# Three dense steps before the attention stage, in other scratch, with types and first dense rows loaded ahead of the table stores

### What does this kernel compute?

```python
edge_index = jnp.stack([src, dst])
x = _layernorm(x + _L0_gnn_ref(x, src, dst, edge_weight, W, b, gamma, beta))           # GCN convolution, batch norm, relu
x = _layernorm(x + _L1_gnn_ref(x, weight, w_comp, self_loop, A1, A2, rel_emb, src, dst, edge_type))  # attention over typed edges
x = _layernorm(x + _L2_gnn_ref(x, edge_index, edge_weight))                            # three propagation steps
x = _layernorm(x + _L3_gnn_ref(x, edge_index, edge_weight1, attr_3, attr_5, W))        # equivariant messages
```

### What was edited?

EARLY goes from 2 to 3; the number of dense steps stays 40, and O3 has seven woven steps in place of eight. The early steps' scratch moves from `wide` into the gathered rows' tile P, which is not read between B and O1; O1's gathers wait until the early rows are stored. SyncE issues the first dense load and the first types ahead of B's table stores. ScalarE takes the first transposed dense rows out during B's last pair, builds the first one-hot rows ahead of the dense steps, copies R's first transposed rows ahead of the third step's first square and takes half of R's first projection in the middle of that step. TensorE makes R's first transposes and projections behind the third step's product instead of behind the whole step.

```diff
@@ -45,7 +45,7 @@
 DW = DK * D
 
 
-EARLY = 2
+EARLY = 3
 DFIRST = {"R": 0, "O1": EARLY, "O2": EARLY + 1 + PAIRS, "O3": EARLY + 2 + 2 * PAIRS}
 ZW = 4 + 2 * D
 SRC, DST = 4, 4 + D
@@ -124,7 +124,12 @@
         left = planes[:, PLANES * BLOCK:PLANES * BLOCK + 7 * PAIRS * PT].rearrange("p (k c t) -> p k c t", k=7, t=PT)
         ta, tb, tm, own = left[:, 0:2], left[:, 2:4], left[:, 4:6], left[:, 6]
         wide = sb("wide", [128, WIDE])
-        dxt, dq, do_ = (wide[:, k * DW:(k + 1) * DW] for k in range(3))
+        dense_late = tuple(wide[:, k * DW:(k + 1) * DW] for k in range(3))
+        dense_early = tuple(planes[:, k * DW:(k + 1) * DW] for k in range(3))
+
+        def scratch(k):
+
+            return dense_early if isinstance(k, int) and k < EARLY else dense_late
         dx = sb("dx", [128, DW])[:, :]
         cgs = wide[0:D, 0:6 * D * SH].rearrange("p (k f n) -> p k f n", k=6, f=D)
         bs2 = wide[0:D, 6 * D * SH:7 * D * SH].rearrange("p (f n) -> p f n", n=SH)
@@ -396,7 +401,7 @@
 
             def dense_store(k):
                 hold(sp, d_set, k + 1)
-                sp.dma_start(dense_rows(out, k), do_).then_inc(d_out, 16)
+                sp.dma_start(dense_rows(out, k), scratch(k)[2]).then_inc(d_out, 16)
 
             def dense_load(k):
                 hold(sp, d_y, k)
@@ -406,7 +411,6 @@
                 for j in range(RING):
                     c = RING * r + j
                     store_table("B", tab_b, c, j, chunk(Z, c, DST))
-            rounds(sp, b_round)
 
             def load_types(c):
                 n = min(PAIR, E - c * PAIR) if isinstance(c, int) else PAIR
@@ -422,11 +426,12 @@
                     if not (isinstance(c, int) and c < 3):
                         store_table("R", tab_r, c - 3, 1 - j, chunk(Z, c - 3, DST))
             dense_load(0)
+            sp.wait_ge(gram_done, 1)
+            load_types(0)
+            rounds(sp, b_round)
             for k in dense_alone("R"):
                 dense_load(k + 1)
                 dense_store(k)
-            sp.wait_ge(d_out, 16 * EARLY)
-            load_types(0)
             for r in range(ROUNDS):
                 r_round(r)
             for c in (PAIRS - 3, PAIRS - 2, PAIRS - 1):
@@ -553,6 +558,7 @@
                 if c:
                     scale_r(c - 1)
             scale_r(PAIRS - 2)
+            pool.wait_ge(d_out, 16 * EARLY)
             for name, prev, table in (("O1", "R", tab_r), ("O2", "O1", tab_o1), ("O3", "O2", tab_o2)):
                 for q in range(2):
                     pool.wait_ge(tabled[prev][q], 16 * PAIRS // 2)
@@ -654,11 +660,12 @@
                         leave_b(c + 1)
                     if not last(c + 2):
                         fetch_b(c + 2)
+                    if last(c + 1):
+                        dense_turned(0)
                     root("B", c)
-            rounds(act, b_round)
-
 
             def dense_turned(k):
+                dxt = scratch(k)[0]
                 hold(act, d_turned, k + 1)
                 hold(act, d_prod, k)
                 copy(dxt[:, 0:512], bank[0][:, :])
@@ -666,27 +673,36 @@
 
             def dense_square1(k):
                 hold(act, d_c1, k + 1)
-                nc.scalar.activation(dq, db, ACT.Square).then_inc(d_q1, 1)
-
-            def dense(k):
+                nc.scalar.activation(scratch(k)[1], db, ACT.Square).then_inc(d_q1, 1)
+
+            def dense_middle(k):
 
 
                 hold(act, d_v1, k + 1)
                 nc.scalar.activation(dstd[:, :], dvar[:, :], ACT.Sqrt, bias=eps[:, 1:2], scale=(1.0 + EPS) / D).then_inc(d_s1, 1)
                 hold(act, d_x2, k + 1)
-                nc.scalar.activation(dq, da, ACT.Relu, scale=1.0 - ALPHA).then_inc(d_relu, 1)
+                nc.scalar.activation(scratch(k)[1], da, ACT.Relu, scale=1.0 - ALPHA).then_inc(d_relu, 1)
                 if not final(k) and not (isinstance(k, int) and k == EARLY - 1):
                     dense_turned(k + 1)
+
+            def dense_again(k):
                 hold(act, d_c2, k + 1)
-                nc.scalar.activation(dq, da, ACT.Square).then_inc(d_q2, 1)
+                nc.scalar.activation(scratch(k)[1], da, ACT.Square).then_inc(d_q2, 1)
                 hold(act, d_v2, k + 1)
                 nc.scalar.activation(dstd[:, :], dvar[:, :], ACT.Sqrt, bias=eps[:, 1:2], scale=(1.0 + EPS) / D).then_inc(d_s2, 1)
 
-            dense_turned(0)
-            for k in dense_alone("R"):
-                dense_square1(k)
-                dense(k)
-            act.wait_ge(d_out, 16 * EARLY)
+            def dense(k):
+                dense_middle(k)
+                dense_again(k)
+            rounds(act, b_round)
+
+            def take_q(c, j, h):
+                hold(act, q_set, 2 * c + h + 1)
+                for b, lo, hi in ((bank[2], 0, 4), (bank[3], 4, TILES)):
+                    q = b[:, 0:(hi - lo) * QW].rearrange("p (t w) -> p t w", w=QW)
+                    copy(cur[:, j, TILES * h + lo:TILES * h + hi], q[:, :, 0:D])
+                    op = copy(qs[:, TILES * h + lo:TILES * h + hi], q[:, :, D:])
+                op.then_inc(q_out, 1)
 
             def fetch_r(c, j):
                 for h in range(2):
@@ -694,12 +710,7 @@
                     evacuate("R", 2 * c + h, h, 2 * D)
                     if h == 0:
                         hold(act, q_used, c)
-                    hold(act, q_set, 2 * c + h + 1)
-                    for b, lo, hi in ((bank[2], 0, 4), (bank[3], 4, TILES)):
-                        q = b[:, 0:(hi - lo) * QW].rearrange("p (t w) -> p t w", w=QW)
-                        copy(cur[:, j, TILES * h + lo:TILES * h + hi], q[:, :, 0:D])
-                        op = copy(qs[:, TILES * h + lo:TILES * h + hi], q[:, :, D:])
-                    op.then_inc(q_out, 1)
+                    take_q(c, j, h)
 
             def squash(c):
                 hold(act, dot_set, c + 1)
@@ -718,8 +729,24 @@
                 for h in range(2):
                     op = nc.scalar.activation(oh[:, h], oh[:, h], ACT.Relu, scale=-1.0, bias=ones[:, 0:1])
                 op.then_inc(types_set, 1)
+
+            def first_rows(h):
+
+                a, b = turns[0]
+                act.wait_ge(turned["R"], h + 1)
+                copy(fx[0:2 * D, h, 0:512], a[0:2 * D, :])
+                copy(fx[0:2 * D, h, 512:CHUNK], b[0:2 * D, 0:CHUNK - 512]).then_inc(fx_set["R"], 1)
             one_hot(0)
-            fetch_r(0, 0)
+            for k in range(2):
+                dense_square1(k)
+                dense(k)
+            for h in range(2):
+                first_rows(h)
+            dense_square1(2)
+            dense_middle(2)
+            take_q(0, 0, 0)
+            dense_again(2)
+            take_q(0, 0, 1)
             squash(0)
 
             def deviation(c, slot):
...
@@ -1184,14 +1211,14 @@
 
             def dense_spread2(k):
                 hold(dve, d_q2, k + 1)
-                v.tensor_reduce(dvar[:, :], groups(dq), AX.X, ALU.add).then_inc(d_v2, 1)
+                v.tensor_reduce(dvar[:, :], groups(scratch(k)[1]), AX.X, ALU.add).then_inc(d_v2, 1)
 
             def dense_norm2(k):
                 hold(dve, d_s2, k + 1)
                 v.reciprocal(dr[:, :], dstd[:, :])
                 settle()
                 hold(dve, d_out, 16 * k)
-                v.scalar_tensor_tensor(groups(do_), groups(da), -1.0, over(dr[:, :]), ALU.mult, ALU.mult).then_inc(d_set, 1)
+                v.scalar_tensor_tensor(groups(scratch(k)[2]), groups(da), -1.0, over(dr[:, :]), ALU.mult, ALU.mult).then_inc(d_set, 1)
 
             for k in dense_alone("R"):
                 for part in (dense_first, dense_spread1, dense_norm1, dense_second, dense_spread2, dense_norm2):
@@ -1449,10 +1476,10 @@
             pe.wait_ge(vv_set, 1)
             t_.matmul(bank[6][:, 128:128 + D], ones[0:32, :], vv[:, :], start=True, stop=True).then_inc(square_done, 1)
 
-            def turn(name, rows, h, k):
+            def turn(name, rows, h, k, to=None):
 
                 for t in range(TILES):
-                    b = turns[h][t // 4]
+                    b = turns[h if to is None else to][t // 4]
                     op = t_.transpose(b[0:k, 128 * (t % 4):128 * (t % 4) + 128], rows[:, TILES * h + t, 0:k], idn[:, :])
                 op.then_inc(turned[name], 1)
 
@@ -1482,6 +1510,8 @@
                 op.then_inc(d_turned, 1)
                 hold(pe, d_xt, k + 1)
                 hold(pe, d_y, k)
+                if isinstance(k, int) and k == 0:
+                    pe.wait_ge(bn_used, 2 * PAIRS)
                 for h, n in enumerate((512, DW - 512)):
                     t_.matmul(bank[2 + h][:, 0:n], ones[0:1, :], t16[0:1, 0:n // D].rearrange("p n f -> p (n f)"), start=True, stop=False)
                 for g in range(DW // 128):
@@ -1491,7 +1521,6 @@
 
             for k in dense_alone("R"):
                 dense(k)
-            pe.wait_ge(d_set, EARLY)
 
             def product(c, t, rhs, n, xb_set, xb_used):
 
@@ -1517,11 +1546,16 @@
```

(11 more changed lines are left out.)

### What does the profiler show before the change?

The page is one execution under the profiler, slowest core; times in us unless marked ns, Lnnn a source line. Parts: engine busy times, 40 slices in busy tenths (PEclk is TensorE's granted clock), DMA queues, the critical chain, the costliest instruction groups (busy, mean ns, idle before and its releaser), DMA issues. The chain is left out here.

```text
span 2680.7 us, 22213 instructions
## 1 busy us (share of the span) xinstructions
PE 958.8 (36%) x5713; PEld 685.5 (26%) x5713; DVE 1713.5 (64%) x3686; ACT 455.5 (17%) x929; POOL 1855.3 (69%) x1976
## 2 busy tenths in 40 slices
PE   0350000011138488888733333333022023532331
PEld 0350000011138355555422222222011012321121
DVE  3300000177758669999878887888788848876752
ACT  0120000000006233434212212111122102111100
POOL 6777777777742457777457776777677757777776
PEclk9995555555558678888855555555555566666665
DMA  5981000011101211111122222222222211111100
GB/s 110 203 277 20 2 2 2 7 15 14 15 6 31 50 51 34 41 50 37 24 52 62 63 64 61 66 61 56 41 52 53 40 17 23 19 19 19 19 12 11
DMA packets 216507, 120.68 MB, mean 45 GB/s; under 512 B 165684, under 2 KB 196002, under 8 KB 216417
## 3 DMA queue, kind: packets, MB, share of 16 engines
q1 hardware_dynamic: 154209, 95.91, 13.4%
q0 software_dynamic: 56448, 23.80, 6.1%
q10 hardware_dynamic: 5760, 0.02, 0.1%
HBM read 70.36 MB, written 52.04 MB: 46 GB/s over the span
## 5 line engine op out<-in xcount | busy, mean ns | idle before, releaser
L461 POOL DMA_INDIRECT P<-tab_o,i_safe x392 | 388.0, 990 | 146.6 <-issue 123.9
L461 POOL DMA_INDIRECT Z<-tab_b,i_ptr x196 | 200.0, 1020 | 143.4 <-DMA tab_b<-Z 78.1
L461 POOL DMA_INDIRECT Z<-tab_o,i_ptr x196 | 191.6, 978 | 76.6 <-issue 76.6
L461 POOL DMA_INDIRECT P<-tab_r,i_safe x196 | 191.5, 977 | 69.9 <-issue 61.1
L571 POOL DMA_INDIRECT out<-P,i_out x196 | 195.3, 996 | 59.7 <-issue 59.7
L1439 PE MATMUL banks<-wide 128*32 128x33 f32 x784 | 45.6, 244 | 532.3 <-DVE wide L1068 532.3
L461 POOL DMA_INDIRECT Z<-aug,i_src x196 | 190.4, 972 | 63.2 <-issue 61.2
L461 POOL DMA_INDIRECT Z<-x,i_dst x196 | 187.2, 955 | 67.8 <-issue 61.5
L487 POOL DMA_INDIRECT aug<-trow,i_aug x196 | 190.4, 971 | 61.2 <-issue 61.2
L1043 DVE TENSOR_TENSOR sw<-dinv,Z 128x14 f32<-128x14 f32 x14 | 2.8, 201 | 353.9 <-DMA Z<-aug,i_src 353.9
L1216 DVE TENSOR_REDUCE msg<-wide 128x64 f32<-128x1024 f32 (+1 forms) x196 | 191.5, 977 | 2.0
(11 more groups left out here) (286 smaller groups left out, 3050.0 us busy)
## 6 DMA issues: line engine op xcount, KB each, us to landing
aug<-wide SPq DMA_DIRECT2D x31, 450.0 KB
dx<-x SPq DMA_DIRECT2D x40, 320.0 KB, 3.1
out<-wide SPq DMA_DIRECT2D x40, 320.0 KB, 2.4
wide<-x SPq DMA_DIRECT2D x31, 400.0 KB
wide<-etype SPq DMA_DIRECT2D x13, 896.0 KB, 5.1
tab_o<-P SPq DMA_DIRECT2D x28, 224.0 KB, 2.1
P<-tab_o,i_safe POOLq DMA_INDIRECT x392, 2.4
tab_o<-Z SPq DMA_DIRECT2D x28, 224.0 KB, 3.3
```

Source lines behind the costliest of these rows:

```text
L461: nc.gpsimd.indirect_dma_start(to(t), None, table, bass.IndirectOffsetOnAxis(ap=index[:, c, t:t + 1], axis=0), bounds_check=limit, oob_is_ ...
```

### What were the times without the change?

| | us |
|---|---|
| median of 3 runs | 2680.12 (2678.27 to 2684.85) |
| the profiled execution | 2682.57, its span 2680.7 |
| VectorE busy | 1713.5 (64%) |
| GpSimd busy | 1855.3 (69%) |
| TensorE busy | 958.8 (36%) |
| ScalarE busy | 455.5 (17%) |
| mean granted TensorE clock | 0.636 of full speed |

### What was expected?

Between B and R, one serial chain through VectorE, ScalarE and TensorE was taken to bound the kernel, not an engine's throughput. R starting 18 us earlier, with O3 priced at nothing, gave 2680.1 - 18 = 2662 us, 2655 to 2671 in 8 of 10.

### Faster or slower?

About level: a run takes 0.36% less time than it did.

The changed kernel takes 2670.64 us in the median (2667.42 to 2676.93, 13 runs) against 2680.88 (2675.06 to 2685.33, 13 runs) for the kernel before: a ratio of 0.9964, 95% interval 0.9956 to 0.9973. That is faster by 10 us, where 18 us were forecast. The profiled execution has a span of 2668.4 us.

A forecast was written before the change was run, and what follows sets the result against it.

The forecast's parts named there:

- The first dense step into the tail of B: Between B and R: load, transposes and product fall into B's tail, removing 11.56 us; first step starts at 897.3 us.
- The added step at 12.51 us: Before R: a third dense step costs 12.51 us, starting at 922.3 and ending at about 938, some 3 us late.
- the first projection before its end: R's opening: first projection at about 927.5 us, inside the third dense step; R's first product at about 945.3, 18 us earlier.
- the shift is kept to R's end: In R: VectorE is busy 93.03 of 100 us, so the 18 us gain lasts and O1's gathers start as much earlier.
- The step taken from O3: In O3: one woven dense step fewer gains nothing, since VectorE waits 6.0 us for a gather and GpSimd sets the pace.
- The other side: Between B and R: third step and R's opening wait on each other, projections follow the step's end; about 2685 us.

### Why the prediction had the direction right and the size wrong

R, the attention stage, takes its 14 pairs of chunks one after the other. VectorE forms each pair's sums; GpSimd gathers the rows four pairs ahead and centres the sums (takes out their mean and works out their variance). The lag of a pair is the time from the end of VectorE's sum to the start of its centring on GpSimd; how long a pair is, is the time from VectorE's first operation of it to that of the next.

- **The cause of the measured 10 us.** R's first VectorE product came 22.0 us earlier, and R itself took 11.4 us longer (375.65 in place of 364.21 us from its first to its last pair start). Most of that, 8.0 us, is in pairs six to nine: VectorE's small copies and the centring's arithmetic on GpSimd fell into the same time from the sixth pair on and not from the tenth. With the centring's arithmetic on GpSimd replaced by four spare gathers of about the same length, R took 357.1 us and the kernel 2649.18 us: against that run the changed kernel loses 21.5 us (2670.64 - 2649.18), and in the profiled executions R is 18.5 us longer (375.65 - 357.14): 12.5 in pairs six to eleven and 6.0 in pairs 12 and 13.
- **The first dense step into the tail of B, the stage ahead of R.** Forecast to start as B ends; it did, 0.09 us after VectorE's last operation of B in place of 11.56 us. Right.
- **The added step at 12.51 us, the first projection before its end.** The three steps started at 895.82, 908.33 and 920.84. The third, forecast some 3 us late because ScalarE copies R's rows first, ended at 935.39, 2.0 us late. The projection was forecast at about 927.5 and came at 924.62. R's first product, forecast 18 us earlier, came 22.0 us earlier, 20.5 us without B's earlier end. This gain was set some 2.5 us too low; 1.0 us of that is behind the projection (16.79 us to the first product in place of 17.79).
- **The step that failed: "in R, VectorE is busy for 93.03 of 100 us, so the shift is kept to R's end".** VectorE does set the pace, but only while GpSimd is not too far behind. GpSimd was busy for 72.37 of the same 100 us, and the prediction left it out of R. It had no slack: gathers of 1.00 us stand 1.30 us apart, and with centring and scaling GpSimd needs 28.9 us a pair, more than VectorE's 27.5. In the kernel before it could start on the first sum at once; R's earlier start leaves GpSimd's first 56 gathers where they were, so the centring of the first pair's sum came 7.40 us after it, and the lag reached 17.5 us, behind which the long pairs begin, four pairs sooner. With the first centring made late by hand in the kernel before, and R starting when it did before, the kernel slowed by 8.7 us to 2689.49. With six of the first 56 gathers left out of the changed kernel, it took 2660.11 us in place of 2670.64.
- **How the two collide.** At a lag of about 18.8 us the centring's element-wise operations run beside VectorE's sums over blocks. In the tenth pair of the changed kernel four small copies took 1.65 us, and 0.93 in a short pair of the kernel before; GpSimd's squaring took 1.53 us and not 0.93. The Trainium skill, page "SBUF — State Buffer", section "Who interferes with whom", says that VectorE's copies can enter a mode that takes the port pair shared with GpSimd, and that then "Whoever issues first gets the shared pair for the whole instruction". The trace agrees with that for the copies: they began at 1218.67 us, before the squaring ended at 1219.33, and took 0.72 us longer than in the short pair, and where GpSimd issued gathers in the same place the four took 0.91 us. That the ports are what the two share here is inferred, not measured. TensorE's products are most of the rest of that long pair: the four behind an idle time of 3.32 us (1.64 in the short pair) ran at a granted clock of 0.52, nearly all at the lower of its two levels, and took 3.63 us in place of 1.98. In all, VectorE was busy for 26.21 us of it and waited 1.32 us for products; with the spare gathers the tenth pair had 25.41 us of work and no such wait. VectorE's waits for products were 11.0 us over R, 1.4 without the centring's arithmetic, but 4.7 of the 11.0 are in pairs 12 and 13, in which GpSimd has no gathers left and catches up, and in pair 13 the four copies took 0.67 us: how the arithmetic makes these two long stays open. What the copies and the products would each cost alone was not measured. That this mutual slowing is what stops the lag near 18.8 us is concluded from the run with spare gathers, where both are missing and the lag goes on to 22.72 us.
- **The step taken from O3, the last propagation stage, priced at nothing.** Borne out: VectorE's waits for gathers there rose from 6.5 to 15.0 us, and the stage took 273.6 us in place of 274.0. O1 to the end took 1.7 us less, which one execution of each cannot tell from chance.
- **The other side** (projections only after the third step's end, about 2685) did not come about: the projections began 11 us before that step ended (924.62 and 935.39).

The measured 2670.64 us lies just inside the far end of the forecast 2655 to 2671, and that is luck in part: against the 11.4 us lost in R stand 4 us of earlier start that the forecast did not count on, 1.5 of them B's.

### What carries over to other kernels?

Read the period of every engine of a loop, not its busy share: GpSimd, 72% busy in a stretch of R and waiting for no other engine there, was full. If such an engine's period is the longer one, the loop runs at the other engine's pace only until a backlog has built up. Part of a head start for the loop then goes into a larger backlog from the first round on (here 11.4 of 22.0 us were lost), unless the fuller engine starts earlier too or gets less work. Ask as well what two engines do at the same moment once their phase has moved: here the nine pairs in which the centring's arithmetic ran beside VectorE's other work took about 27.5 us, as with that arithmetic left out, and the pairs in which it fell beside VectorE's small copies took some 2 us more.

### What was not expected of the hardware?

In these runs two engines locked in phase without a semaphore between the operations concerned: the time from VectorE's sum to GpSimd's centring stood at 18.77 to 18.79 us over pairs 9 to 11 of the changed kernel, and over pairs 7 to 11 with six first gathers fewer; with the first centring made late in the kernel before, it stayed between 18.10 and 18.83 us over pairs 6 to 11. With the centring's arithmetic on GpSimd replaced by four gathers, the time grew through the same value to 22.72 us, and VectorE kept to 27.5 us a pair.
